# GpSimd makes the low parts of the feed-forward's first tokens, and two weight casts move between the last token tiles

## What was changed

POOL takes over the low parts of act 0 and rest 0 (`pool_split`) behind its last scaling, each as soon as its high part is there, the second also behind the first; they have a semaphore of their own, `split_pool`, and `wait_low` picks the right one for PE. DVE loses these two instructions. ACT makes the high part of w1 0 in the turn t = 7, behind the `act_t` of tile 6, and that of w1 1 in the turn t = 8, behind the `act_t` of tile 7, in place of both at the start of the feed-forward. The low parts of w1 stay on DVE where they were.

```diff
--- before.py
+++ after.py
@@ -1255,9 +1255,6 @@
                                     ALU.subtract, ALU.mult).then_inc(jn.normed, 1)
             if t == 5 and then is not None:
                 splits.dve(dve, "x0")
-            if t == 5 and then is None:
-                dve_split(dve, "act", 0)
-                dve_split(dve, "rest", 0)
         if then is not None:
             jobs, rest = early(then)
             dve_projection(dve, then, jobs[TT - 3])
@@ -1291,6 +1288,8 @@
             if t == 4 and then is None:
                 act_split(act, "act", 0)
                 act_split(act, "rest", 0)
+            if t >= TT - 1 and then is None:
+                act_split(act, "w1", t - TT + 1)
         if then is not None:
             act.wait_ge(jn.ready, jn.end)
             splits.act(act, "x1")
@@ -1300,7 +1299,7 @@
 
     w1_loaded, w2_loaded = sem("w1_loaded"), sem("w2_loaded")
     ff_product, ff_gelu, ff_inner = sem("ff_product"), sem("ff_gelu"), sem("ff_inner")
-    split_high, split_low = sem("split_high"), sem("split_low")
+    split_high, split_low, split_pool = sem("split_high"), sem("split_low"), sem("split_pool")
     ff_biased, ff_down, ff_out, out_stored = sem("ff_biased"), sem("ff_down"), sem("ff_out"), sem("out_stored")
 
     def w1_part(w, m):
@@ -1333,9 +1332,24 @@
     BEFORE = [("act", 0), ("rest", 0), ("w1", 0), ("w1", 1)]
     FF_SPLITS = BEFORE + [p for i in range(B * FT) for p in after_inner(i) + [("inner", i)]]
 
+    BY_POOL = BEFORE[:2]
+
     def is_split(kind, x):
 
         return FF_SPLITS.index((kind, x)) + 1
+
+    def wait_low(eng, kind, x):
+
+        if (kind, x) in BY_POOL:
+            eng.wait_ge(split_pool, BY_POOL.index((kind, x)) + 1)
+        else:
+            eng.wait_ge(split_low, is_split(kind, x) - len(BY_POOL))
+
+    def pool_split(pool, kind, x):
+        raw, high, low = ff_parts(kind, x)
+        pool.wait_ge(split_high, is_split(kind, x))
+        nc.gpsimd.tensor_tensor(low, raw, high.bitcast(F32), ALU.subtract).then_inc(split_pool, 1)
+        pool.wait_ge(split_pool, BY_POOL.index((kind, x)) + 1)
 
     def act_split(act, kind, x):
         raw, high, low = ff_parts(kind, x)
@@ -1364,9 +1378,9 @@
         def up(i):
             half, m = i // FT, i % FT
             if m == 0:
-                pe.wait_ge(split_low, is_split("rest", half))
+                wait_low(pe, "rest", half)
             if half == 0:
-                pe.wait_ge(split_low, is_split("w1", m))
+                wait_low(pe, "w1", m)
             if i >= 2:
                 pe.wait_ge(ff_inner, i - 1)
             cols = slice(half * SQ, (half + 1) * SQ)
@@ -1383,7 +1397,7 @@
             rows = slice((t % 4) * 128, (t % 4 + 1) * 128)
             for m in parts:
                 if t % 4 == 0:
-                    pe.wait_ge(split_low, is_split("inner", FT * (t // 4) + m))
+                    wait_low(pe, "inner", FT * (t // 4) + m)
                 for n, (a, w) in enumerate(((ff_high, w2_high), (ff_high, w2_low), (ff_low, w2_high))):
                     mm = nc.tensor.matmul(PS[:, 4 + t % 4, 0:D], a[:, m, rows], w[:, m, :],
                                           start=(m == 0 and n == 0), stop=(m == FT - 1 and n == 2))
@@ -1403,8 +1417,6 @@
         down(TT - 1, range(FT))
 
     def act_ff(act):
-        for part in BEFORE[2:]:
-            act_split(act, *part)
         for i in range(B * FT):
             act.wait_ge(ff_product, i + 1)
             if i >= 2:
@@ -1581,6 +1593,9 @@
             pool.wait_ge(join1.normed, join1.end)
             pool_bias(pool, join2)
             pool_scale(pool, S_CROSS)
+            pool.wait_ge(S_CROSS.scaled, 10)
+            for part in BY_POOL:
+                pool_split(pool, *part)
             pool.wait_ge(join2.normed, join2.end)
             for t in range(TT):
                 o = nc.gpsimd.tensor_tensor(resid[:, t, :], resid[:, t, :], brows[:, 3, :], ALU.add)
```

## What the kernel has to compute

```python
h1 = _ln(x, n1_g, n1_b)
x = _attn(h1, h1, q1, k1, v1, o1_w, o1_b, heads) + x
h2 = _ln(x, n2_g, n2_b)
x = _attn(h2, context, q2, k2, v2, o2_w, o2_b, heads) + x
h3 = _ln(x, n3_g, n3_b)
proj = h3 @ ff_w1 + ff_b1
a, g = jnp.split(proj, 2, axis=-1)
ff = a * jax.nn.gelu(g, approximate=False) @ ff_w2 + ff_b2
return ff + x
```

## Baseline

| | us |
|---|---|
| median of 3 runs (lowest, highest) | 935.91 (933.89, 936.53) |
| the profiled execution | 930.57 |
| its span, first to last instruction | 928.8 |
| PE busy in the span | 844.5 |
| DVE busy | 617.0 |
| ACT busy | 470.6 |
| POOL busy | 78.2 |
| span time of the feed-forward's first matmul | 814.29 |

### Its profile

How to read it: one execution, slowest core, us unless ns; L and a number is a source line. 1 busy time by engine, 2 the same in 40 slices (tenths; PEclk the granted TensorE clock), 3 DMA queues, 4 the chain that set the end, 5 groups by cost and what they waited for, 6 DMA issues and landing times.

```text
span 928.8 us, 11352 instructions
## 1 busy us (share of the span) xinstructions
PE 844.5 (91%) x4148; PEld 462.4 (50%) x4148; DVE 617.0 (66%) x1158; ACT 470.6 (51%) x682; POOL 78.2 (8%) x107
## 2 busy tenths in 40 slices
PE   4769989999999999999988699999999998699998
PEld 3646744444466675333324443333333333378988
DVE  4245547777583646799956597999999971656132
ACT  4523445454543441567785304766677777555030
POOL 3200000400004021000000300000000000120000
PEclk9979989999998997799999756999999999889999
DMA  6938768542401074222134320222222001400000
GB/s 222 271 102 239 230 169 254 174 116 60 118 26 41 21 231 124 65 70 70 37 66 73 109 72 1 53 53 53 53 53 53 2 2 43 198 1 1 29 1 29
DMA packets 30967, 83.18 MB, mean 90 GB/s; under 512 B 5173, under 2 KB 9213, under 8 KB 28607
## 3 DMA queue, kind: packets, MB, share of 16 engines
q1 hardware_dynamic: 30110, 79.71, 30.3%
q0 software_dynamic: 800, 2.73, 1.1%
HBM read 56.12 MB, written 25.89 MB: 88 GB/s over the span
## 4 chain that ended last, share of the span: by engine, by line
PE 60%; DVE 25%; DMA 6%; ACT 4%; issue 3%; POOL 1%; SPq 0%; DVEq 0%; ACTq 0%; POOLq 0%
PE PS L859 17%; PE PS L802 13%; DVE maxp L961 10%; PE PS L1376 8%; PE PS L553 8%; PE PS L839 6%; DVE negm L961 5%; PE PS L1388 4%; DMA k_d<-split 2%; PE PS L1200 2%; DMA ca_nat<-in_ca 2%; DVE turned L994 1%; ACT probs L925 1%; DVE out_t L1005 1%; DMA q_sl<-msplit 1%
## 5 line engine op out<-in xcount | busy, mean ns | idle before, releaser
L925 ACT ACTIVATE probs<-PS 128x1024 f32<-128x1024 f32 (+1 forms) x336 | 311.7, 971 | 150.0 <-PE PS L839 144.6
L961 DVE TENSOR_REDUCE maxp<-PS 128x1 f32<-128x512 f32 x448 | 280.1, 679 | 47.0 <-PE PS L802 46.0
L802 PE MATMUL PS<-k_sl,q_sl 48*128 48x512 f32 (+3 forms) x640 | 262.1, 489 | 24.4 <-DMA q_sl<-q_d 11.8
L802 PEld LDWEIGHTS PS<-k_sl,q_sl 48*128 48x128 f32 (+2 forms) x640 | 119.2, 199 | 201.5 <-DVE maxp L961 121.5
L839 PE MATMUL PS<-q_sl,k_sl 50*128 50x512 f32 (+3 forms) x672 | 203.2, 433 | 8.2 <-ACT probs L925 5.2
L961 DVE TENSOR_REDUCE negm<-PS 128x1 f32<-128x512 f32 (+1 forms) x192 | 121.0, 679 | 27.7 <-PE PS L802 27.6
L839 PEld LDWEIGHTS PS<-q_sl,k_sl 50*128 50x128 f32 (+2 forms) x672 | 102.6, 191 | 55.8 <-ACT probs L925 24.4
L859 PE MATMUL PS<-probs,v2c 128*32 128x512 f32 x640 | 87.4, 615 | 1.0
L591 DVE TENSOR_TENSOR split<-PS,split 128x512 fp32r<-128x512 f32 (+3 forms) x54 | 34.6, 649 | 47.9 <-ACT split L568 47.9
L859 PE MATMUL PS<-probs,v0c 128*64 128x512 f32 (+1 forms) x256 | 62.6, 610 | 0.0
L568 ACT CAST split<-PS 128x512 fp32r<-128x512 f32 (+3 forms) x54 | 29.8, 553 | 60.2 <-PE PS L553 51.7
(11 more groups left out here) (178 smaller groups left out, 981.0 us busy)
## 6 DMA issues: line engine op xcount, KB each, us to landing
k_d<-split SPq DMA_DIRECT2D x20, 512.0 KB, 3.6
q_d<-split SPq DMA_DIRECT2D x12, 512.0 KB, 3.1
k_sl<-k_d SPq DMA_DIRECT2D x8, 640.0 KB
k_sl<-k_d SPq DMA_DIRECT2D x40, 128.0 KB
q_sl<-q_d SPq DMA_DIRECT2D x40, 128.0 KB
k_sl<-k_d SPq DMA_DIRECT2D x20, 256.0 KB
w_raw<-in_ff_w SPq DMA_DIRECT2D x1, 3840.0 KB, 11.6
k_d<-split SPq DMA_DIRECT2D x10, 256.0 KB, 3.9
```

The costliest lines, as they stand in the source:

```text
L802: nc.tensor.matmul(PS[0:a.qt, SBANKS[k % 3], 0:cn], q_view(g)[f:f + a.rows, j // a.stack, q * a.qt:(q + 1) * a.qt], k_view(g)[f:f + a.rows ...
L925: nc.scalar.activation(probs[0:a.size[t], x % PRING, :, 0:a.nq], PS[0:a.size[t], 2 * (x % 2):2 * (x % 2) + 2, 0:a.nq], ACT.Exp, scale=a.sc ...
L961: nc.vector.tensor_reduce((maxp if nch > 1 else negm)[0:a.qt, g.turn, o:o + 1], PS[0:a.qt, SBANKS[k % 3], 0:a.chunks[c][1]], AX.X, ALU.max ...
```

## Expected

PE is busy 91% of the span; the bound addressed was its wait in join2 for DVE and ACT before the feed-forward. -1.97 + 1.67 - 2.08 = -2.38 took the median 935.91 to 933.5 us, range 930.4 to 936.7.

## On the chip

The edit hardly moved the run time (-0.37%).

The changed kernel takes 931.95 us (median of 22 runs, 928.97 to 939.91), the kernel before beside it 936.57 (22 runs, 931.25 to 942.59). The ratio is 0.9963, with a 95% interval of 0.9946 to 0.998: about 3.5 us less, between 1.9 and 5.1 (the two medians lie 4.6 apart, inside that interval). The profiled execution took 929.86 us, with a span of 928.1.

A forecast was written before the change was run, and what follows sets the result against it.

The forecast's parts named there:

- Low parts off DVE, -1.97: DVE in join2: without the two low parts, tile 6's add begins at 802.99 instead of 804.96, a gain of 1.97 us.
- Held once, +1.67: DVE, tile 5's xhat pair in join2: held once, by POOL's first low part, costing 1.67 us; chance 0.35.
- Cast pulled forward, -2.08: ACT, end of join2: first weight cast ahead of the last act_t, so PE starts the feed-forward 2.08 us earlier.
- T: The moment the last xhat of join2 ends on DVE, 809.94 in the profile before.
- The clock, 0: PE's clock: falls at about 805 again, with as long a slow start of the feed-forward, so 0 us.
- Nothing held: Rival, DVE in join2: tile 5's xhat pair runs beside POOL unheld, -4.05 us, so 931.9; chance 0.27.
- Held twice: Rival, DVE in join2: POOL's second part gets between tile 5's short and long xhat, -1.05 us, so 934.9; chance 0.25.
- POOL too slow: Rival, POOL in join2: the two low parts need more than 5.0 us, making the program slower; 938.9 at 8 us; chance 0.08.

The follow-up runs named there:

- the casts alone: Changed kernel with only ACT's weight casts moved, low parts still on DVE: ratio 0.9991 to the kernel before; tile 0's join2 add to first feed-forward matmul 23.95 us.
- POOL alone: Only the low parts moved to POOL, ACT's casts left in place: ratio 1.0021 to the kernel before; tile 0's join2 add to first feed-forward matmul 25.66 us.
- the four pieces: Changed kernel with POOL's first low part cut into four queued instructions of 256 columns: 22.73 us from tile 0's join2 add to the first feed-forward matmul.
- the two pieces: Changed kernel with POOL's first low part cut into two queued instructions of 512 columns: 23.14 us from tile 0's join2 add to the first feed-forward matmul.
- the added subtractions: Kernel before plus five POOL subtractions of 1024 columns of constants in join2's early tiles: 31.46 us from tile 0's add to the first feed-forward matmul.

## Looking back

### Why the prediction was right, and where its sizes were off

The forecast was 933.5 us, -2.38 by a sum of three terms, and I put half of the chances on a change within 0.3%. Measured are 931.95 and a ratio 0.37% below one: the time lies in the range, but the kind that I held likeliest was missed by a little, and the interval (0.20% to 0.54%) leaves it open on which side of that line the change lies. The stretch gained 3.16. The time by itself would have misled: 931.95 is next to the 931.9 of the rival in which nothing is held, and only the 1.52 us in the trace tell the two apart.

*Low parts off DVE, -1.97.* As forecast: tile 6's add follows the long xhat directly.

*Held once, +1.67.* The mechanism was right: one xhat held, the short one, by POOL's first part; the second part came too late to get between. The size was off: 1.52 - 0.31 = 1.21. (From its own 801.45 and 2.67 the term would even be 1.72.) Two things make up the 0.46. When the xhat was ready, POOL's first part had 1.46 us left (806.27 - 804.81), 0.21 less than forecast, since it took 2.34 and not the 2.67 scaled from a bias add. A per-column price taken from a short instruction carries the fixed part of each with it. And the term counted all of that as lost, but the held xhat ended only 0.06 us behind POOL's part: 0.25 of its own 0.31 us passed while it was held. The estimate of 2.3 from the Trainium skill ("GPSIMD Engine Reference", section 3.1), which I set beside it, agrees with the 2.34. The two terms together, forecast at -0.30, came out at -0.77 at tile 6's add.

*Cast pulled forward, -2.08.* Right in kind, and T + 1.97 in place of T + 2.27. Of the prices for w_low, 0.96 undisturbed and 1.30 held, I took the held one because the bias adds start at T again, and it took 0.99. Where in a bias add it begins was left out of that. POOL, in the changed kernel (timeline):

```profile
811.71 0.87 POOL L1601 TENSOR_TENSOR resid<-resid,brows 128x320 f32<-128x320 f32 x1 [3.90 <-DVE xhat L1254]
812.53 1.58 POOL L1601 TENSOR_TENSOR resid<-resid,brows 128x320 f32<-128x320 f32 x1
```

w_low begins at 812.40, 0.18 us ahead of the first add's end, and is hardly held; it is POOL's second add that takes 1.58 in place of 0.87. Before, w_low began at 812.84 with about 0.5 us of POOL's fourth add to go, and took 1.30. The forecast's own figures would have shown it: adds from T + 0.07, 0.834 us each, and w_low at T + 0.82, ahead of the first one's end by 0.08. The whole of the miss in the stretch, 0.78 us, is these two sizes, 0.46 and 0.30, up to rounding.

*The clock, 0.* The fall came again and the slow start was 4.5 us again, as forecast. That the term came out at nothing is in part luck: in the other profiles with the first inner tile behind the join, the slow start lasts between 3.8 us (the casts alone) and 5.4 (POOL alone).

*The rivals.* Nothing held: no, 1.52 us. Held twice: not in the changed kernel, but the four pieces, the two pieces and the added subtractions show both xhat held where POOL has an instruction queued, which is the reason I gave against it here. POOL too slow: no, 2.34 + 1.45 = 3.8 us and not over 5.0.

### What to carry to other kernels

Work moved to GpSimd is not free for VectorE even when nobody waits for its result: a fast SBUF-to-SBUF instruction beside it is held for the rest of GpSimd's instruction, and once more if another is queued, so place GpSimd's work under instructions like those that kept their time here: the adds with an operand in PSUM and the statistics with one operand in SBUF. The larger gain came from a cast put where its engine waited anyway, and a still larger one from asking what the next stage's first work really needs. A change of a few us in one stage is measured from that stage's first instruction to the end, since what precedes it drifts by more than that from run to run.

### What the runs showed that I had not expected

A memset on GpSimd, which reads no tile, holds VectorE's fast instructions as well (1.07 us in place of 0.31). And the two collisions trade places: moving tile 5's root 0.39 us forward gained 0.09, since tile 6 then met GpSimd's second part (0.89 us in place of 0.31).
